# Attention stage of a Trainium2 kernel: output projections two row blocks at a time, every step's PSUM banks seeded by ScalarE, the maxima of the first three units spread by TensorE

## The chip, the cores and the metric

One NeuronCore of one Trainium2 chip. The metric is the device time of the whole program in microseconds (us), the median of three runs. TensorE (PE in the rows) multiplies, ScalarE (ACT) computes exponentials and copies, VectorE (DVE) reduces and adds, GpSimd (POOL) adds in SBUF, and SyncE (SP) issues DMAs.

## The reference, cut to what matters

Two batches of 2048 tokens of 256 features pass a recurrent layer and then the attention with experts that the change touches. Eight heads of 64 are taken in pairs, so that there are four pairs per batch.

```
x = x + rnn(layernorm(x))                       # first stage, not changed
x = x + ffn(layernorm(x))
# ffn:
q, k = x @ Wq, x @ Wk                           # 8 heads of 64
v    = sum_e wv[e] * (x @ Wv[e])                # 2 of 5 experts chosen per head
attn = softmax(q * scale @ k.T) @ v
out  = sum_e (mask_o[e] * attn) @ Wo[e]         # 2 of 5 experts, summed over heads
```

## The kernel before, in words

The function `attend` writes out the order of each engine by hand. The work is 512 steps, `STEPS`. A unit `u` (32 of them) is 512 queries of one pair of heads, and its 16 steps `j` each take 128 keys. Each engine runs the steps in blocks of two (`BLOCK`), called "block j=0, 2, ... 14" of a unit below. In a block TensorE computes

- `scores` of both steps (line 1068) into two pairs of PSUM banks, `s_pair`;
- `maximum` (line 1027): a coarse product into `mx_ps`, of a later unit. VectorE reduces it (line 912), and the largest of a unit are the shift of its softmax, which therefore must be known before the unit's first scores. `lead(g)` says how far ahead the maxima are. It grows by one in the blocks j=14 of unit 0, j=6 and j=14 of unit 1 and j=6 of unit 2, and there one more maximum is computed. There is one `mx_ps`, so the next one waits for VectorE;
- work "beside" (the table `BESIDE`), which borrows a bank of the pair that the block's first exponential has read: projections of tokens (blocks 0 and 2), the sums of the exponentials (block 4), transposes of them and of the output (block 6), and in units 17 to 24, 30 and 31 the output projection below;
- `product` of the two steps before (line 1080), exponentials times values.

The shift gets into the scores by seeding: ScalarE writes the shift, spread over the partitions as `shift_t`, into the banks (`seed`, line 1234), and the scores are accumulated on it. Where the pair's banks had held "turned" or "projected" data in the block before, the second step's banks are not seeded (`seeded`) but get the shift from a matmul with the matrix `pick` (`shifts`, line 1059): 33 steps, besides the first two steps of all.

`shift_t` comes from VectorE's `shift` (queries on the partitions, 8 numbers each) by two DMAs that SyncE issues at j=8 of the unit before: out to DRAM, and back as one row for all partitions (`spread_shift`). For unit 0 TensorE spreads it, with 8 matmuls into `mx_ps` (line 1036), and ScalarE copies it.

The output projection takes 128 token rows `f` at a time. `turn_acc` transposes 320 columns of accumulated expert outputs (line 1120: two transposes of 128 columns and one of 64), `turned_over` copies them to SBUF (lines 1259 and 1260), `project_rows` multiplies by `Wo` (line 1133: six matmuls of 256 columns), `finish` on VectorE adds the residual (line 959), and SyncE stores. Of the 32 row blocks the first 16 go beside the steps of units 17 to 24, two per unit, the next 6 beside units 30 and 31, and the last 10 (`IN_TAIL` and on) after all steps. The last four need GpSimd's `mix` of the last unit (lines 857 to 868). GpSimd also adds half of the exponentials of each step (`add_high`, line 883).

Of the kernel before, what the change touches and what calls it, by code (L numbers as in the profile page):

```python
# [488 lines left out]
CONSTS = 7  # L489
# [29 lines left out]
def turned_in(g):  # L519

    u, j = divmod(g, UNIT)
    if UNIT + 1 <= u < UNIT + 9 and j in (8, 10):
        return 2 * (u - UNIT - 1) + (j == 10)
    if u in (NU - 2, NU - 1) and j in (0, 8, 10):
        return JT + 3 * (u - NU + 2) + (0, 8, 10).index(j)
    return None


def projected_in(g):

    for lag in (BLOCK, 2 * BLOCK):
        if g >= lag and turned_in(g - lag) is not None and ((g - lag) % UNIT == 10) == (lag == 2 * BLOCK):
            return turned_in(g - lag)
    return None
# [7 lines left out]
IN_TAIL = JT + 6  # L542
# [3 lines left out]
for _g in range(0, STEPS, BLOCK):  # L546
# [6 lines left out]
    if projected_in(_g) is not None:  # L553
        _what.append(("projected", projected_in(_g)))
    if _u and _j == 6:
        _what += [("columns", _u - 1), ("rows", _u - 1)]
    if turned_in(_g) is not None:
        _what.append(("turned", turned_in(_g)))
# [9 lines left out]
def seeded(g):  # L568

    n, second = divmod(g, BLOCK)  # L570
    return n > 0 and not (second and any(what in ("turned", "projected") for what, _ in BESIDE[g - 1 - BLOCK]))


def seeds(g):
    return sum(seeded(x) for x in range(g + 1))
# [7 lines left out]
def attend(nc, dram, wq, wk, wo, ident, gates, out):  # L583
# [3 lines left out]
    with ExitStack() as ctx:  # L587
# [6 lines left out]
        def sem(name):  # L594
            return ctx.enter_context(nc.semaphore(name))
# [9 lines left out]
        pick = sb("pick", [P, P], F32R)  # L605
# [31 lines left out]
        shift_ready, shift_turned, shift_0_in, seed_in = sem("shift_ready"), sem("shift_turned"), sem("shift_0_in"), sem("seed_in")  # L637
# [35 lines left out]

        def projected_bank(f):
            return mx_ps[:, f % 2, 0:D] if tail_rows(f) else beside("projected", f)[:, 0:D]
# [19 lines left out]
        with nc.Block() as block:  # L695

            @block.sync
            def _(sp):
# [37 lines left out]
                def spread_shift(u):  # L736
# [4 lines left out]
                    sp.wait_ge(shift_out, 16 * u)  # L741
                    if u >= 2:
                        sp.wait_ge(s_full, 2 * UNIT * (u - 1))
                        sp.wait_ge(seed_in, seeds(UNIT * (u - 1) - 1))
# [12 lines left out]
                sp.dma_start(wo_sb[0:DH, 2, :], wo[2 * P:XV]).then_inc(wo_in, 16)  # L757
# [6 lines left out]
                for g in range(STEPS + 4):  # L764
# [12 lines left out]
                    if j == 8 and u < NU - 1:  # L777
                        spread_shift(u + 1)
# [5 lines left out]
                    if g + 5 < STEPS and turned_in(g + 5) is not None:  # L784
                        load_rows(turned_in(g + 5))
# [538 lines left out]
```

## Time and profile before

| | |
|---|---|
| median of 3 runs | 1659.52 us (1659.04 to 1661.0) |
| the profiled execution | 1658.3 us, its span 1656.4 us |
| TensorE matmul busy | 1534.4 us, 93% |
| ScalarE busy | 1187.1 us, 72% |
| VectorE busy | 1090.9 us, 66% |
| GpSimd busy | 1303.9 us, 79% |
| first exponential of the attention stage | at 279.76 us |
| exponentials of a block, each | 1022 ns mean |

A time between the first exponentials of two successive blocks is the length of a block. TensorE's granted clock is a share of 2.4 GHz: 1.00 is 2.4 GHz and 0.50 is 1.2 GHz.

### The profile page before, as it was taken

How to read it: one execution, taken by the hardware profiler on the slowest of the kernel's cores; microseconds unless marked ns; L12 is line 12 of the kernel's file. 1: busy time of each engine (PE TensorE's matmuls, PEld its weight loads, DVE VectorE, ACT ScalarE, POOL GpSimd, SP SyncE). 2: the span in 40 equal slices, each digit the busy share in tenths (PEclk: the TensorE clock that was granted, in tenths of full speed). 3: DMA queues.
4: the chain of work that ended last, by engine and by line, in shares of the span. 5: the costliest groups of instructions: out<-in, count | busy, mean ns of one | idle time of the engine just before them, and what ended most of it. 6: DMA issues, size and time to landing. Idle time of an engine off the chain costs nothing. (4 is left out here: it accounts for less than half of the span.)

```text
span 1656.4 us, 23767 instructions
## 1 busy us (share of the span) xinstructions
PE 1534.4 (93%) x7655; PEld 646.3 (39%) x7655; DVE 1090.9 (66%) x1530; ACT 1187.1 (72%) x1516; POOL 1303.9 (79%) x1090
## 2 busy tenths in 40 slices
PE   6987746899999999999999999999999999999997
PEld 5984412233333333333333333333333333333333
DVE  7108944666777777777777777666676667787621
ACT  2322322677888888888888887777777778888773
POOL 1005438577899999999999999888888899997774
PEclk9998976999999999999999999999999999999999
DMA  3003542112112111211122223222212221100112
GB/s 124 0 1 114 168 158 85 42 55 61 54 56 61 55 55 55 62 54 55 55 66 66 65 68 105 74 74 75 74 60 75 76 61 55 30 14 14 33 29 68
DMA packets 100822, 105.63 MB, mean 64 GB/s; under 512 B 38048, under 2 KB 78048, under 8 KB 100192
## 3 DMA queue, kind: packets, MB, share of 16 engines
q1 hardware_dynamic: 100704, 104.18, 20.7%
q8 instruction: 59, 0.97, 0.3%
q14 instruction: 59, 0.48, 0.1%
HBM read 83.58 MB, written 20.57 MB: 63 GB/s over the span
## 5 line engine op out<-in xcount | busy, mean ns | idle before, releaser
L912 DVE TENSOR_REDUCE tops<-mx_ps 128x2 f32<-128x1024 f32 x512 | 625.4, 1221 | 370.2 <-PE mx_ps L1027 369.0
L1212 ACT ACTIVATE probs<-s_ps 128x1024 f32<-128x1024 f32 x512 | 501.0, 1022 | 208.3 <-PE s_ps L1068 104.5
L883 POOL TENSOR_TENSOR sum_hi<-sum_hi,probs 128x512 f32<-128x512 f32 x448 | 575.3, 1284 | 52.5 <-ACT probs L1212 37.9
L1234 ACT ACTIVATE s_ps<-shift_t 128x1024 f32<-128x1024 f32 x477 | 482.0, 1024 | 29.8 <-DMA shift_t<-shift_dram 8.8
L1068 PE MATMUL s_ps<-q_s,k_s 64*128 64x512 f32 x2048 | 496.5, 598 | 3.5 <-ACT s_ps L1234 3.5
L1080 PE MATMUL av<-probs,v_sb 128*64 128x512 f32 x2048 | 492.7, 602 | 0.0
L1027 PE MATMUL mx_ps<-k_hi,q_hi 64*128 64x512 f32 x1024 | 300.4, 583 | 29.7 <-DVE tops L912 27.7
L940 DVE TENSOR_TENSOR sum_ps<-probs,sum_ps 128x512 f32<-128x512 f32 x416 | 287.3, 691 | 32.8 <-ACT probs L1212 13.5
L1068 PEld LDWEIGHTS s_ps<-q_s,k_s 64*128 64x128 f32 x2048 | 182.4, 186 | 151.2 <-ACT s_ps L1234 104.5
L827 POOL TENSOR_TENSOR mixed_v<-xv_c,gates 128x640 f32<-128x640 f32 x128 | 159.4, 1267 | 92.0 <-DMA xv_c<-xv_dram 90.8
L1080 PEld LDWEIGHTS av<-probs,v_sb 128*64 128x64 f32 x2048 | 133.4, 136 | 250.8 <-issue 230.4
L1027 PEld LDWEIGHTS mx_ps<-k_hi,q_hi 64*128 64x128 f32 x1024 | 96.7, 186 | 342.6 <-DVE tops L912 225.7
L857 POOL TENSOR_TENSOR mixed_o<-o_rows,chosen 128x640 f32<-128x640 f32 x128 | 158.5, 1260 | 5.6 <-ACT o_rows L1252 4.9
L199 POOL TENSOR_SCALAR xn<-x_sb,sm 128x256 f32<-128x256 f32 x32 | 42.0, 1325 | 146.7 <-DVEq L290 146.7
L1009 PE MATMUL s_ps<-xc,w_pair 128*64 128x512 f32 x480 | 118.5, 615 | 4.6
L834 POOL TENSOR_TENSOR mixed_v<-mixed_v 128x512 f32<-128x512 f32 x64 | 81.6, 1275 | 0.7
L868 POOL TENSOR_TENSOR acc<-acc,mixed_o 128x640 f32<-128x640 f32 x48 | 74.6, 1553 | 0.2
L863 POOL TENSOR_TENSOR acc<-acc,mixed_o 128x640 f32<-128x640 f32 x48 | 74.4, 1549 | 0.2
L435 ACT ACTIVATE h_t<-z,bias 128x128 f32 (+1 forms) x96 | 30.1, 364 | 59.3 <-PE z L330 57.4
L1009 PEld LDWEIGHTS s_ps<-xc,w_pair 128*64 128x64 f32 x480 | 29.7, 138 | 69.0 <-issue 37.2
L319 PE MATMUL z<-xn_t,wi_sb 128*128 (+1 forms) x384 | 52.4, 282 | 1.7 <-DVE xn_t L221 0.9
L840 POOL TENSOR_TENSOR v_sb<-mixed_v 128x256 f32<-128x256 f32 x64 | 48.8, 763 | 5.4 <-PE av L1080 1.1
(117 smaller groups left out, 1128.6 us busy)
## 6 DMA issues: line engine op xcount, KB each, us to landing
xc<-x2t_dram SPq DMA_DIRECT2D x60, 512.0 KB, 4.1
xv_c<-xv_dram SPq DMA_DIRECT2D x64, 320.0 KB, 4.4
shift_t<-shift_dram SPq DMA_DIRECT2D x31, 512.0 KB, 4.7
xv_dram<-tok_sb SPq DMA_DIRECT2D x32, 160.0 KB, 1.8
x_sb<-x SPq DMA_DIRECT2D x4, 1024.0 KB, 7.4
x_dram<-x_sb SPq DMA_DIRECT2D x8, 512.0 KB, 5.6
x2t_dram<-xn_t SPq DMA_DIRECT2D x8, 512.0 KB, 3.3
x<-x_dram SPq DMA_DIRECT2D x32, 128.0 KB, 3.8
```

Of the source, the lines that this page charges most:

```text
L827: linked(e.tensor_tensor(mixed_v[:, j], xv_c[t % 3][:, j].unsqueeze(1).to_broadcast([P, 2, E, DH]), gates[:, j0 + j, p % PAIRS * 2:p % PAI ...
L834: linked(e.tensor_tensor(m[:, :, 0:4:2, :], m[:, :, 0:4:2, :], m[:, :, 1:4:2, :], ALU.add), v_link, v_links)
L857: linked(e.tensor_tensor(mixed_o[:, j], o_rows[:, 2 * batch + j].unsqueeze(2).to_broadcast([P, 2, E, DH]), chosen[:, 2 * batch + j].unsque ...
L883: e.tensor_tensor(a, a0, x, ALU.add).then_inc(hi_added, 1)
L912: v.tensor_reduce(tops[:, u % 2, i, c, :], mx_ps[:], AX.X, ALU.max).then_inc(mx_free, 1)
L940: v.tensor_tensor(to[:], x, former, ALU.add).then_inc(lo_added, 1)
L1009: ins = mm(bank_of(key)[half, :], w_pair[p % 2][:, k, 0 if what == "k" else 1, half], tokens[:, k, :], start=(k == 0), stop=(k == DC - 1))
L1027: ins = mm(mx_ps[:, h, :], q_hi[u % SLOTS][HALVES[h], i * P:(i + 1) * P], k_hi[p % 2][HALVES[h], c * CH:(c + 1) * CH], start=True, stop=True)
L1068: mm(s_ps[2 * pair_of(g) + h], k_s[p % 2][HALVES[h], j * P:(j + 1) * P], q_s[u % SLOTS][HALVES[h], :], start=False, stop=True, skip_group_ ...
L1080: ins = mm(av[HALVES[h], :], v_sb[p % 2][:, j, h, :], probs[g % PBUF][:, h, :], start=(j == 0), stop=(j == UNIT - 1))
L1212: a(probs[g % PBUF][:], s_pair[pair_of(g)][:], ACT.Exp, scale=SCALE).then_inc(exp_done, 2)
L1234: a(s_pair[pair_of(g)][:], shift_t[u % 2][:].bitcast(F32), ACT.Copy).then_inc(seed_in, 1)
```

## The change

- Both row blocks of a unit are transposed in block j=8, in the two banks of one pair, and projected in block j=10 into the two halves of one bank. In units 30 and 31 this also happens in blocks 0 and 2, so that 8 row blocks go there and 8 are left for the end. `finish` of either row block waits until both are projected.
- Outside of the tail, each row block is transposed by four full transposes, the last being a repetition, so that the whole bank has been written. One copy of 384 columns takes the place of two, and `wo_sb` has its zeros in the other half.
- All steps from the third on are seeded by ScalarE. `pick` and `shifts` are gone. The first two steps' banks get their shift directly from 16 matmuls, 8 for each pair.
- The shifts of units 1 and 2 are spread by TensorE too: 8 matmuls beside block j=12 of the unit before, and a copy of 1024 columns on ScalarE. SyncE's DMAs for them are gone.
- GpSimd's sums over experts stay as they are.

```diff
 def turned_in(g):
     u, j = divmod(g, UNIT)
-    if UNIT + 1 <= u < UNIT + 9 and j in (8, 10):
-        return 2 * (u - UNIT - 1) + (j == 10)
-    if u in (NU - 2, NU - 1) and j in (0, 8, 10):
-        return JT + 3 * (u - NU + 2) + (0, 8, 10).index(j)
-    return None
+    n = None
+    if UNIT + 1 <= u < UNIT + 9 and j == 8:
+        n = u - UNIT - 1
+    if u in (NU - 2, NU - 1) and j in (0, 8):
+        n = JT // 2 + 2 * (u - NU + 2) + j // 8
+    return [] if n is None else [2 * n, 2 * n + 1]
...
+    return turned_in(g - BLOCK) if g >= BLOCK else []
...
-IN_TAIL = JT + 6
+IN_TAIL = JT + 8
+BY_TENSOR = 3
...
+    if _j == 12 and _u + 1 < BY_TENSOR:
+        _what += [("shift", _u + 1)] * 2
+    _what += [("turned", f) for f in turned_in(_g)]
...
-                    if j == 8 and u < NU - 1:
+                    if j == 8 and BY_TENSOR - 1 <= u < NU - 1:
                         spread_shift(u + 1)
...
-                    eng.wait_ge(rows_done, f + 1)
+                    eng.wait_ge(rows_done, f + 1 if tail_rows(f) else f - f % 2 + 2)
...
+                def spread_shift(u, banks):
+
+                    pe.wait_ge(shift_ready, u + 1)
                     for h in range(2):
                         for i in range(4):
+                            ins = mm(banks[:, h, i * P:(i + 1) * P], shift[:, u % 2, h, i:i + 1].to_broadcast([P, P]),
+                                     ident_r[:], start=(i == 0), stop=True, skip_group_check=True)
+                    return ins
...
-                    for k in range(3):
-                        w = P if k < 2 else DH
-                        ins = nc.tensor.transpose(bank[0:w, k * P:(k + 1) * P], a[:, k * P:k * P + w], ident[:])
+                    for k, at in enumerate((0, P, XV - P, XV - P)):
+                        if k < 3 or not tail_rows(f):
+                            ins = mm(bank[:, k * P:(k + 1) * P], a[:, at:at + P], ident[:], start=(k == 0), stop=True,
+                                     is_transpose=True, skip_group_check=True)
...
+                spread_shift(0, s_pair[0])
+                spread_shift(0, s_pair[1]).then_inc(shift_turned, 1)
...
                 def seed(g):
...
+                            elif what == "shift":
+                                act.wait_ge(shift_copied, of + 1)
+                            elif what == "turned":
+                                act.wait_ge(turned_out, of + 1)
+                            elif what == "projected":
+                                act.wait_ge(y_ready, of + 2)
...
+                def shift_over(u):
+                    act.wait_ge(shift_turned, u + 1)
+                    if u >= 2:
+                        act.wait_ge(seed_in, seeds(UNIT * (u - 1) - 1))
+                    a(shift_t[u % 2][:], shift_banks(u)[:], ACT.Copy).then_inc(shift_copied, 1)
...
-                    a(acc_t[f % 2][:, 0:2, :], bank[:, 0:2 * P].rearrange("p (c n) -> p c n", c=2), ACT.Copy)
-                    a(acc_t[f % 2][0:DH, 2, :], bank[0:DH, 2 * P:3 * P], ACT.Copy).then_inc(turned_out, 1)
+                    a(acc_t[f % 2][:], bank[:, 0:3 * P].rearrange("p (c n) -> p c n", c=3), ACT.Copy).then_inc(turned_out, 1)
```

On TensorE, from block j=8 of unit 18, in the kernel before (`acc_in` is a row block's expert outputs, `wo_sb` the output weights, `mx_ps` a maximum, `av` the products):

```order
L1120 MATMUL s_ps<-ident,acc_in 128x128 x2
L1120 MATMUL s_ps<-ident,acc_in 64x128
L1080 MATMUL av<-probs,v_sb 64x512 x4
L1027 MATMUL mx_ps<-k_hi,q_hi 128x512 x2
L1068 MATMUL s_ps<-q_s,k_s 128x512 x2
L1059 MATMUL s_ps<-shift_t,pick 128x512 x2
L1068 MATMUL s_ps<-q_s,k_s 128x512 x2
L1027 MATMUL mx_ps<-k_hi,q_hi 128x512 x2
L1133 MATMUL s_ps<-wo_sb,acc_t 64x256 x6
L1120 MATMUL s_ps<-ident,acc_in 128x128 x2
L1120 MATMUL s_ps<-ident,acc_in 64x128
L1080 MATMUL av<-probs,v_sb 64x512 x4
```

The same place on TensorE in the changed kernel:

```order
L1072 MATMUL s_ps<-ident,acc_in 128x128 x8
L1032 MATMUL av<-probs,v_sb 64x512 x4
L999 MATMUL mx_ps<-k_hi,q_hi 128x512 x2
L1020 MATMUL s_ps<-q_s,k_s 128x512 x4
L999 MATMUL mx_ps<-k_hi,q_hi 128x512 x2
L1086 MATMUL s_ps<-wo_sb,acc_t 64x256 x12
L1032 MATMUL av<-probs,v_sb 64x512 x4
```

Both row blocks' transposes now stand in block 8 and both projections in block 10, and the shift matmul between the scores is gone; so are those of the blocks j=12 and j=0, and the second projection of block 14, which are not in these rows.

On ScalarE, from the exponentials of block j=8 of unit 18, in the kernel before (`acc_t` is the transposed row block, `s_ps<-shift_t` a seed):

```order
L1212 ACTIVATE probs<-s_ps 128x1024 x2
L1234 ACTIVATE s_ps<-shift_t 128x1024
L1259 ACTIVATE acc_t<-s_ps 128x256
L1260 ACTIVATE acc_t<-s_ps 64x128
L1212 ACTIVATE probs<-s_ps 128x1024 x2
L1234 ACTIVATE s_ps<-shift_t 128x1024
L1259 ACTIVATE acc_t<-s_ps 128x256
L1260 ACTIVATE acc_t<-s_ps 64x128
L1212 ACTIVATE probs<-s_ps 128x1024 x2
L1234 ACTIVATE s_ps<-shift_t 128x1024 x2
```

The same place on ScalarE in the changed kernel:

```order
L1169 ACTIVATE probs<-s_ps 128x1024 x2
L1197 ACTIVATE s_ps<-shift_t 128x1024
L1228 ACTIVATE acc_t<-s_ps 128x384 x2
L1197 ACTIVATE s_ps<-shift_t 128x1024
L1169 ACTIVATE probs<-s_ps 128x1024 x2
L1197 ACTIVATE s_ps<-shift_t 128x1024 x2
```

Between the exponentials of block 8 and of block 10 ScalarE now has two copies and two seeds, and in block 10 a second seed that waits for VectorE's `finish` of both row blocks.

On ScalarE in unit 0 of the changed kernel, from the exponentials of block j=12 on, the copy of unit 1's shift stands between two seeds:

```order
L1169 ACTIVATE probs<-s_ps 128x1024 x2
L1197 ACTIVATE s_ps<-shift_t 128x1024
L1203 ACTIVATE shift_t<-s_ps 128x1024
L1197 ACTIVATE s_ps<-shift_t 128x1024
L1169 ACTIVATE probs<-s_ps 128x1024 x2
L1197 ACTIVATE s_ps<-shift_t 128x1024 x2
```

In the kernel before, this place has the two seeds alone, and the DMAs of `spread_shift` write `shift_t`.

## Rows read from the trace of the kernel before

**Rows 1.** The page, part 1: busy time of each engine
```profile
...
PE 1534.4 (93%) x7655; PEld 646.3 (39%) x7655; DVE 1090.9 (66%) x1530; ACT 1187.1 (72%) x1516; POOL 1303.9 (79%) x1090
...
```

**Rows 2.** Timeline of ScalarE, 440 to 520 us (start, us, engine, line)
```profile
...
478.05 1.94 ACT L1212 ACTIVATE probs<-s_ps 128x1024 f32<-128x1024 f32 x2 [0.66 <-PE s_ps L1068]
...
483.50 1.94 ACT L1212 ACTIVATE probs<-s_ps 128x1024 f32<-128x1024 f32 x2 [0.74 <-PE s_ps L1068]
...
487.86 1.94 ACT L1212 ACTIVATE probs<-s_ps 128x1024 f32<-128x1024 f32 x2 [0.41 <-issue]
...
```

**Rows 3.** Timeline of ScalarE, 1141 to 1170 us
```profile
...
1145.38 1.94 ACT L1212 ACTIVATE probs<-s_ps 128x1024 f32<-128x1024 f32 x2 [0.74 <-PE s_ps L1068]
...
1148.32 0.37 ACT L1259 ACTIVATE acc_t<-s_ps 128x256 f32<-128x256 f32 x1
...
1150.29 2.12 ACT L1212 ACTIVATE probs<-s_ps 128x1024 f32<-128x1024 f32 x2 [1.45 <-issue]
...
1166.90 2.12 ACT L1212 ACTIVATE probs<-s_ps 128x1024 f32<-128x1024 f32 x2 [2.70 <-PE s_ps L1068]
...
```

**Rows 4.** Timeline of TensorE, 1141 to 1170 us
```profile
...
1144.24 1.88 PE L1068 MATMUL s_ps<-q_s,k_s 64*128 64x512 f32 x8
...
1146.46 0.55 PE L1120 MATMUL s_ps<-ident,acc_in 128*128 128x128 f32 x3
...
1149.15 1.02 PE L1068 MATMUL s_ps<-q_s,k_s 64*128 64x512 f32 x4
...
1151.42 1.52 PE L1133 MATMUL s_ps<-wo_sb,acc_t 128*64 128x256 f32 x12
...
```

**Rows 5.** Timeline of VectorE, 1141 to 1170 us
```profile
...
1153.02 0.41 DVE L959 TENSOR_TENSOR y<-s_ps,x 128x256 f32<-128x256 f32 x1
...
```

**Rows 6.** Timeline of ScalarE, 205 to 335 us
```profile
...
314.17 1.94 ACT L1212 ACTIVATE probs<-s_ps 128x1024 f32<-128x1024 f32 x2 [0.40 <-issue]
...
326.93 1.97 ACT L1234 ACTIVATE s_ps<-shift_t 128x1024 f32<-128x1024 f32 x2 [6.46 <-DMA shift_t<-shift_dram]
...
```

**Rows 7.** Timeline of the SyncE queue, 205 to 335 us
```profile
...
321.37 0.33 SPq L745 DMA_DIRECT2D shift_t<-shift_dram  x1
...
```

**Rows 8.** Timeline of ScalarE, 333 to 425 us
```profile
...
336.94 1.94 ACT L1212 ACTIVATE probs<-s_ps 128x1024 f32<-128x1024 f32 x2 [0.37 <-issue]
...
348.37 1.94 ACT L1212 ACTIVATE probs<-s_ps 128x1024 f32<-128x1024 f32 x2 [0.67 <-PE s_ps L1068]
...
356.04 1.94 ACT L1212 ACTIVATE probs<-s_ps 128x1024 f32<-128x1024 f32 x2 [1.45 <-PE s_ps L1068]
...
369.11 1.94 ACT L1212 ACTIVATE probs<-s_ps 128x1024 f32<-128x1024 f32 x2 [0.41 <-issue]
...
377.39 1.94 ACT L1212 ACTIVATE probs<-s_ps 128x1024 f32<-128x1024 f32 x2 [2.01 <-issue]
...
383.54 1.94 ACT L1212 ACTIVATE probs<-s_ps 128x1024 f32<-128x1024 f32 x2 [0.37 <-issue]
...
```

**Rows 9.** Stretches of 2 us (PE, PEld, DVE, ACT, POOL busy; granted clock; DMA)
```profile
...
349.00:351.00 2.00, 0.34 (x4) 0.00 (x0) 1.90 (x3) 1.97 (x3) 2.00 (x2) 1.00 0.00 0
...
374.00:376.00 2.00, 2.00 (x8) 0.83 (x6) 0.20 (x1) 1.38 (x2) 1.81 (x2) 0.50 0.00 0
...
```

**Rows 10.** Timeline of TensorE, 205 to 335 us
```profile
...
271.53 1.94 PE L1036 MATMUL mx_ps<-ident_r,shift 128*128 128x128 f32 x8 [1.64 <-DVE shift L919]
...
```

**Rows 11.** Timeline of TensorE, 1612 us to the end
```profile
...
1628.41 2.81 PE L1133 MATMUL mx_ps<-wo_sb,acc_t 128*64 128x256 f32 x24
1631.15 0.55 PE L1120 MATMUL s_ps<-ident,acc 128*128 128x128 f32 x3
...
1633.87 0.55 PE L1120 MATMUL s_ps<-ident,acc 128*128 128x128 f32 x3
...
```

**Rows 12.** Timeline of GpSimd, 1612 us to the end
```profile
...
1639.24 1.53 POOL L868 TENSOR_TENSOR acc<-acc,mixed_o 128x640 f32<-128x640 f32 x1
...
```

More of the change, by code:

```diff
@@ L565, in pair_of @@
     return (n + second) % 2
-def seeded(g):
-    n, second = divmod(g, BLOCK)
-    return n > 0 and not (second and any(what in ("turned", "projected") for what, _ in BESIDE[g - 1 - BLOCK]))
 def seeds(g):
-    return sum(seeded(x) for x in range(g + 1))
+    return g - 1
 def summed(g):
@@ L672, in turned_bank, with shift_banks @@
             return s_ps[2 + f % 2] if tail_rows(f) else beside("turned", f)
+        def shift_banks(u):
+            return s_pair[next(pair_of(g) for g in BESIDE if ("shift", u) in BESIDE[g])] if u else s_pair[1]
         def projected_bank(f):
-            return mx_ps[:, f % 2, 0:D] if tail_rows(f) else beside("projected", f)[:, 0:D]
+            if tail_rows(f):
+                return mx_ps[:, f % 2, 0:D]
+            return beside("projected", f - f % 2)[:, f % 2 * D:(f % 2 + 1) * D]
         def x_chunk(key):
@@ L799, in _ @@
                 e.memset(ones[:], 1.0).then_inc(consts, 1)
[L800 to L809 removed]
+                e.memset(wo_sb[0:DH, 2, :], 0.0).then_inc(consts, 1)
                 v_links, o_links = [0], [0]
@@ L964, in _ @@
                     u, j = divmod(g, UNIT)
-                    if g and projected_in(g - BLOCK) is not None:
-                        finish(projected_in(g - BLOCK))
+                    for f in projected_in(g - BLOCK) if g else ():
+                        finish(f)
                     if j == 8 and u:
@@ L1132, in project_rows @@
                         for half in HALVES:
-                            ins = mm(bank[half, :], acc_t[f % 2][:, k, half], wo_sb[:, k, :], start=(k == 0), stop=(k == 2))
+                            ins = mm(bank[half, :], acc_t[f % 2][:, k, half], wo_sb[:, k, :],
+                                     start=(k == 0 and (tail_rows(f) or f % 2 == 0)), stop=(k == 2), skip_group_check=True)
                     ins.then_inc(rows_done, 1)
@@ L1158, in _ @@
                     for step in (g, g + 1):
-                        if not seeded(step):
-                            shifts(step)
                         scores(step)
@@ L1163, in _ @@
                         maximum(m)
-                    for n, (what, of) in enumerate(BESIDE[g]):
-                        first_read(g, n)
+                    for n, (what, of) in enumerate(dict.fromkeys(BESIDE[g])):
+                        first_read(g, 1 if what == "shift" else n)
                         if what == "projection":
@@ L1274, in _ @@
                         seed(g + BLOCK)
-                    for what, of in BESIDE[g]:
+                    for what, of in dict.fromkeys(BESIDE[g]):
                         if what == "projection":
@@ L1281, in _ @@
                             rows_over(of)
+                        elif what == "shift":
+                            shift_over(of)
                         elif what == "turned":
                             turned_over(of)
-                    if g + BLOCK < STEPS and seeded(g + BLOCK + 1):
+                    if g + BLOCK + 1 < STEPS:
                         seed(g + BLOCK + 1)
```

112 lines of the change are left out of this document (28 added, 84 removed).

## The prediction

> **What bounds the kernel now.** I read the page first, for who is busy: TensorE is 93% busy by its matmul rows [rows 1]. The timelines then show why a block takes as long as it does. In the steady state a block with nothing beside it takes 4.36 us (487.86 less 483.50), and the one with eight transposes, of the sums and of the output, 5.45 us (483.50 less 478.05) [rows 2]. ScalarE's exponentials in these wait for TensorE's scores or for nothing that is shown, by 0.4 to 0.7 us. So from unit 3 on TensorE sets the pace while maxima are computed, and what TensorE is given or spared beside the steps moves the end. ScalarE matters where it makes a seed late, since the scores wait for it.
>
> Three places differ. In the first units the blocks are longer: 22.77 us pass from the exponentials of block j=12 of unit 0 to those of block j=2 of unit 1 (314.17 to 336.94), because unit 1's first seeds waited 6.46 us for the DMA of the shift [rows 6, 8]. That DMA was issued only at 321.37, when the one before it had landed [rows 7]. In the last two units no maxima are left in most blocks, and blocks come down to a chain of exponential, seed and scores. After the last step there is a serial tail of ten row blocks, each 2.72 us (1633.87 less 1631.15) [rows 11].
>
> **Units 17 to 24 (eight times).** From block j=8 to the next unit's block 0 the kernel before takes 21.52 us (1145.38 to 1166.90), of which block 8, with three transposes, takes 4.91 [rows 3]. After the change block 8 has eight full transposes, as the block of 5.45 us has [rows 2]. Block 10 has two projections. A projection costs 1.37 us: 24 matmuls took 2.74 (1628.41 to 1631.15), and a row block has twelve of these records [rows 11]. With about 0.1 us in which TensorE waits for the block's first exponential (my estimate), block 10 takes 4.36 + 2.74 + 0.1 = 7.2 us. Blocks 12 and 14 become plain, 4.36 each. The sum is 21.37 us, 0.15 less than before.
>
> What a removed pair of shift matmuls costs on the path is small: with it, scores to projection is 2.27 us (1149.15 to 1151.42), and without it, scores to transposes is 2.22 (1144.24 to 1146.46), so 0.05 us [rows 4]. So I price them by the stretch, and they are in the sum above. The Trainium skill, "TensorE: Matmul & The Clock Gate", section "Back-to-back issue gap", puts a 512-column matmul at about 216 ns behind the one ahead; by that the 33 removed steps would give back an estimated 7 us, which the rows do not bear out but which I keep as a rival.
>
> I take 0.15 us less per unit, 1.2 us in all. The bounds: 0.4 less per unit (3 us) if the transposes in one shape pack better than three of mixed widths, and 0.2 more (1.6 us) if ScalarE is late, as follows.
>
> **Where ScalarE could be late.** In block 8 it now has two exponentials (1.94 [rows 2]), a seed (1.0, half of the 1.97 for two [rows 6]), two copies of 384 columns (one of 256 takes 0.37 [rows 3]; I estimate 0.47 each), and a seed (1.0): 4.9 us, or 5.1 with a wait for its own copy of some 0.2. TensorE begins the next scores about 1.1 us before the exponentials that read them, and the second step's 0.7 later (estimates), so the second seed is wanted at 5.45 − 1.1 + 0.7 = 5.05 after the block began. It is on time or 0.1 late. In block 10 the second seed waits for both `finish`. Projections begin 1.13 us after the exponentials (1151.42 less 1150.29) [rows 3, 4] and end 2.8 later, at 3.95. Two `finish` of 0.41 end at 4.85 [rows 5], the seed at 6.0. From the transposes at 1146.46 to the next scores at 1149.15 are 2.69 us, with 0.5 of transposes, so products and a maximum are 2.2 [rows 4]. TensorE comes to the scores that need this seed at 1.13 + 2.74 + 2.2 + 0.7 = 6.8. It is hidden with 0.8 us to spare. What is queued behind the waiting seed on ScalarE is the next block's exponentials, due at 7.2. With that cover gone (a residual row or an output buffer that comes late), every us beyond 0.8 is lost. VectorE waits for nothing new meanwhile; the maximum behind it is computed after the products.
>
> **The last two units and the tail.** Each of units 30 and 31 gets one more row block, 0.5 for transposes and 1.37 for the projection. Eight full transposes in place of three put 0.57 on block 8 and on block 0. In block 0 ScalarE also copies the output (512 columns, about 0.6), which makes it the slower one by 0.3. Two seeds more for the second steps are hidden under the projections. In unit 31 the projection of block 14, which stood ahead of the last products, goes to block 10, and a wait or two for exponentials go with it (estimate 0.3). I get +2.5 us for unit 30 and +1.9 for unit 31. The tail has two row blocks fewer, 2 × 2.72 = 5.4 [rows 11], and one copy instead of two saves 0.05 in each of the others: −5.7. The tail cannot be held up by GpSimd: its last mix ends at 1640.77 (1639.24 + 1.53) [rows 12]. With two row blocks fewer the transposes at 1631.15 are those of row block 26, and row block 30, the first that needs this mix, comes four periods of 2.67 later, at 1641.8. That leaves 1.0 us, and mix and transposes follow the same last sums. Net −1.3 us. Bounds: +1 if ScalarE binds in four blocks instead of two, −3 if the last two units hide the copies.
>
> **The start.** The first shift is spread by 16 matmuls instead of 8. Eight took 1.94 us, at the lower clock [rows 10], so TensorE is 1.8 us longer there; but the next maxima no longer wait for ScalarE's copy (1.0), and four shift matmuls of 512 columns at the lower clock go, for which I estimate 1.6 by the same columns per us. I take −0.8 us (0 to −2.5, the clock included).
>
> **Units 0 to 2.** The spread of unit 1's shift is ready for TensorE in time: its last maximum is reduced two blocks before. Eight of these matmuls at the full clock are half of 1.94, 1.0 us, with the wait for the exponential 1.1. The copy takes 1.0 on ScalarE and leaves the second seed at most 0.1 late. So block 12 is 5.55 us. Block 14 has the extra maximum, which costs 2.2 us (7.67 from 348.37 to 356.04, against 5.45 for a block j=6 without it [rows 2, 8]): 6.55. Block 0 with a projection is 6.15 (383.54 less 377.39) [rows 8]. Together 18.25 for the 22.77 of before: −4.5. For unit 2 the DMA wait was nearly hidden: block 14 took 8.28 us (369.11 to 377.39) [rows 8], 1.7 more than 6.55, and I put these down to the clock. After the wait for the extra maximum TensorE ran at 0.50, 1.2 GHz [rows 9], whereas after the same wait at 349 to 351 it stayed at 1.00. So the spread in block 12 costs 1.2 there, and 1.7 come back if the clock stays up. Which way it goes at each of the two boundaries I can't tell from two cases, one of each sort, and take one fall for the two: −4.5 − 0.5 + 1.7 = −3.3 us. Bounds −5.0 (none) and −1.6 (both).
>
> **The sum.** −1.2 − 1.3 − 0.8 − 3.3 = −6.6 us. Against the profiled execution, 1658.3 us (span 1656.4), that is 1651.7; its median stood 1.2 us above that execution, so I forecast 1652.9 us.
>
> **The rivals.**
> - The pairing costs in ten units: ScalarE's second seeds after two copies, in blocks 8 and, at the end, 0, come 0.3 to 0.5 us late instead of 0.1. Twelve such blocks give +4 to +5, and the time is 1657 to 1658.5, within or near 0.2% of before. For it: ScalarE's work in block 8 fills the time to 0.05 us. Against it: where ScalarE has one copy of 512 columns, in the block of 5.45 us, its exponentials still wait 0.74 us for TensorE [rows 2]. Chance 0.2.
> - The first units gain little: the clock falls after both extra maxima, and again in the blocks j=6. Then 1656. Chance 0.08.
> - The other side, slower: the second seed after a double projection, which waits for VectorE's second `finish`, comes 2 us later than I have it, since a residual row or an output buffer is late. Of these 0.8 are covered. Twelve such blocks then cost 1.2 each, 14 us, and the time is 1667. It decides from 1.6 us late on, where twelve times 0.8 eat the gain and 3.3 us more. ScalarE takes its queue in order: the Trainium skill, "PSUM — Partial Sum Buffer", section "Engine vs sequencer instructions", calls its queue strictly first in, first out, so the exponentials would stand behind that seed. Against it: `finish` follows the projection by 0.1 us [rows 4, 5]. Chance 0.07.
> - The removed shift matmuls are worth 0.2 us each: 33 of them 5 us more than I count, 1647.5 us. For it: each has as many columns as a scores matmul. Against it: the stretch of 2.27 [rows 4]. Chance 0.07.
>
> The likeliest has 0.58, with a range of its own of 1649.5 to 1656. For 8 in 10 I take 1648.5 to 1658. A measurement of this kernel tells about 0.2%, 3.3 us, from no change. Faster by more than that holds most of the likeliest, the clock's case in part and the last one: 0.70; within 0.22; slower 0.08.
>
> **What would show it.** In units 17 to 24 the exponentials of block 8 and of block 10 lie 5.5 and 7.2 us apart, those of blocks 12 and 14 4.36, and a unit takes 44.4 us. The scores' rows after block 8 wait at most 0.1 for a seed, and no seed after `finish` makes exponentials wait. Unit 1's first exponential comes 12.1 us after that of unit 0's block 12, with no DMA as releaser of a seed. The tail has 8 row blocks of 2.7 us. I would be wrong by a seed that waits for `y`, by blocks 0 and 8 above 5.8 us, or by a tail whose transposes wait for GpSimd.

## The result, and the profile after

| | before | after |
|---|---|---|
| median | 1659.52 us (1659.04 to 1661.0) | 1651.05 us (1648.76 to 1655.12) |
| profiled execution, its span | 1658.3, 1656.4 us | 1648.76, 1646.9 us |

The ratio is 0.995 (95%: 0.9935 to 0.9966): the changed kernel is faster by 0.5%. These medians are each of five executions (the table of the kernel before says three runs). The five of the changed kernel lie further apart, over 6.4 us, than the five of the kernel before, over 2.0. Both profiled executions are quicker than their medians, by 1.2 and by 2.3 us. The spans differ by 9.5 us, and I first split these by section. The first border is the start of TensorE's spread of unit 0's shift, the others are the first exponentials of a block each time:

| section | before | after | difference | predicted |
|---|---|---|---|---|
| up to the spread of unit 0's shift, nothing of which is changed | 271.53 | 269.29 | −2.24 | none |
| from there to the exponentials of unit 0, j=2 | 15.45 | 15.46 | 0 | −0.8 |
| units 0 (from j=2) to 2 | 133.06 | 131.32 | −1.7 | −3.3 |
| units 3 to 16 | 566.95 | 566.94 | 0 | 0 |
| units 17 to 24 | 358.37 | 355.46 | −2.9 | −1.2 |
| units 25 to 29 | 196.74 | 196.72 | 0 | 0 |
| units 30, 31 and the tail | 114.35 | 111.69 | −2.7 | −1.3 |

The first row is a difference between executions, not of the kernels: in the ten traces of this case the same part takes 269.29 to 275.99 us. The medians carry this too, so I read what a part of the change is worth from the sections behind it. The change is worth 7.3 us in these two executions, where I had −6.6. One execution of the last but one experiment was in a slow state, at 1987.4 us with a mean granted clock of 0.74, and is left out of its median.

The page of the changed kernel, part 1, against [rows 1]: TensorE has lost 8 us of matmul rows, ScalarE has gained 29, with 33 seeds more.

```profile
PE 1526.4 (93%) x7633; PEld 644.4 (39%) x7633; DVE 1098.3 (67%) x1530; ACT 1216.5 (74%) x1519; POOL 1303.4 (79%) x1085
```

Block 8 and block 10 of unit 20, timeline of ScalarE after, against [rows 3]. L1228 is a copy of a transposed row block, L1197 a seed, L948 `finish`:

```profile
1143.17 0.85 ACT L1228 ACTIVATE acc_t<-s_ps 128x384 f32<-128x384 f32 x2
1144.19 1.03 ACT L1197 ACTIVATE s_ps<-shift_t 128x1024 f32<-128x1024 f32 x1 [0.17 <-ACT acc_t L1228]
1145.69 1.94 ACT L1169 ACTIVATE probs<-s_ps 128x1024 f32<-128x1024 f32 x2 [0.47 <-PE s_ps L1020]
...
1150.46 1.03 ACT L1197 ACTIVATE s_ps<-shift_t 128x1024 f32<-128x1024 f32 x1 [1.77 <-DVE y L948]
1152.70 1.94 ACT L1169 ACTIVATE probs<-s_ps 128x1024 f32<-128x1024 f32 x2 [1.22 <-PE s_ps L1020]
1157.05 1.94 ACT L1169 ACTIVATE probs<-s_ps 128x1024 f32<-128x1024 f32 x2 [0.41 <-issue]
```

Block 10 lasts 7.01 us (1152.70 less 1145.69) and block 12 is plain with 4.35. The two copies are on time: after them and the seed, exponentials still wait 0.47 us for TensorE. The seed that waits 1.77 us for `finish` delays nothing, for behind it the exponentials wait another 1.22 us for scores. TensorE in the same place, against [rows 4], has no wait in it:

```profile
1144.54 1.88 PE L1020 MATMUL s_ps<-q_s,k_s 64*128 64x512 f32 x8
1146.76 2.81 PE L1086 MATMUL s_ps<-wo_sb,acc_t 128*64 128x256 f32 x24
1149.40 1.89 PE L1032 MATMUL av<-probs,v_sb 128*64 128x512 f32 x8
1151.56 1.88 PE L1020 MATMUL s_ps<-q_s,k_s 64*128 64x512 f32 x8
```

The two projections take 2.64 us (1149.40 less 1146.76).

The first boundary, timeline of ScalarE after, against [rows 6]. No seed waits for a DMA; L1203 is the copy of unit 1's shift:

```profile
311.94 1.94 ACT L1169 ACTIVATE probs<-s_ps 128x1024 f32<-128x1024 f32 x2 [0.41 <-issue]
...
314.88 1.01 ACT L1203 ACTIVATE shift_t<-s_ps 128x1024 fp32r<-128x1024 f32 x1
316.05 1.03 ACT L1197 ACTIVATE s_ps<-shift_t 128x1024 f32<-128x1024 f32 x1 [0.17 <-ACT shift_t L1203]
317.41 2.00 ACT L1169 ACTIVATE probs<-s_ps 128x1024 f32<-128x1024 f32 x2 [0.33 <-PE s_ps L1020]
...
325.69 1.94 ACT L1169 ACTIVATE probs<-s_ps 128x1024 f32<-128x1024 f32 x2 [4.28 <-issue]
```

Block 12 takes 5.47 us. Block 14 takes 8.28, 1.7 more than the 6.55 I had. From block 12 of unit 0 to block 2 of unit 1 it is 19.90 us, where it was 22.77 before and 18.25 in the prediction without a fall of the clock. TensorE's timeline, and stretches with the granted clock (the column after the five engines), say why:

```profile
313.02 1.11 PE L1008 MATMUL s_ps<-ident_r,shift 128*128 128x128 f32 x8
...
320.27 0.57 PE L999 MATMUL mx_ps<-k_hi,q_hi 64*128 64x512 f32 x2 [1.78 <-DVE tops L901]
320.77 3.51 PE L1032 MATMUL av<-probs,v_sb 128*64 128x512 f32 x8
```

```profile
318.00:320.00 2.00, 0.49 (x4) 0.00 (x0) 1.90 (x3) 1.97 (x3) 1.49 (x2) 1.00 0.00 0
...
322.00:324.00 2.00, 2.00 (x6) 0.24 (x2) 0.11 (x1) 0.00 (x0) 2.00 (x3) 0.50 0.00 0
```

TensorE waits 1.78 us for VectorE to free `mx_ps`, and then runs its eight products at 0.50, 1.2 GHz: 3.51 us instead of 1.94. The same happens in block j=6 of unit 1, which takes 9.32 us, where before it took 7.67 with the clock up [rows 8, 9]. In block 14 of unit 1, on the other hand, the clock stayed up (6.65 us), where before it fell.

In the kernel before, the clock fell behind the extra maximum of block 14 of unit 0 as well, which [rows 9] does not show. A stretch of the kernel before:

```profile
322.00:324.00 2.00, 2.00 (x8) 0.47 (x6) 1.16 (x1) 0.00 (x0) 0.00 (x0) 0.58 0.33 25
```

The tail after, timeline of TensorE, against [rows 11]. Its period is 2.67 us (1631.19 less 1628.52 in the starts of the projections):

```profile
1627.30 0.55 PE L1072 MATMUL s_ps<-ident,acc 128*128 128x128 f32 x3
1628.52 1.52 PE L1086 MATMUL mx_ps<-wo_sb,acc_t 128*64 128x256 f32 x12 [0.67 <-ACT acc_t L1228]
...
1631.19 1.52 PE L1086 MATMUL mx_ps<-wo_sb,acc_t 128*64 128x256 f32 x12 [0.67 <-ACT acc_t L1228]
...
1637.97 0.55 PE L1072 MATMUL s_ps<-ident,acc 128*128 128x128 f32 x3
```

GpSimd's last `mix`, against [rows 12], ends at 1636.93, 1.04 us before the transposes at 1637.97 that read it:

```profile
1635.39 1.54 POOL L857 TENSOR_TENSOR acc<-acc,mixed_o 128x640 f32<-128x640 f32 x1
```

### The profile page after: what moved, and what is told of

It is laid out like the page before. It is cut to its first block and busy times, and to the rows that moved or that the text cites. A ratio compares the mean times of both kernels' runs of the same rounds, so it can differ in the third digit from the quotient of the medians.

```text
span 1646.9 us, 23717 instructions
## 1 busy us (share of the span) xinstructions
PE 1526.4 (93%) x7633; PEld 644.4 (39%) x7633; DVE 1098.3 (67%) x1530; ACT 1216.5 (74%) x1519; POOL 1303.4 (79%) x1085
## 5 line engine op out<-in xcount | busy, mean ns | idle before, releaser
L1197 ACT ACTIVATE s_ps<-shift_t 128x1024 f32<-128x1024 f32 x510 | 515.4, 1024 | 44.5 <-DVE y L948 19.2
L1020 PE MATMUL s_ps<-q_s,k_s 64*128 64x512 f32 x2048 | 489.8, 596 | 1.6 <-ACT s_ps L1197 1.6
L999 PE MATMUL mx_ps<-k_hi,q_hi 64*128 64x512 f32 x1024 | 294.1, 570 | 28.8 <-DVE tops L901 27.7
```

The costliest lines, as they stand in the source:

```text
L999: ins = mm(mx_ps[:, h, :], q_hi[u % SLOTS][HALVES[h], i * P:(i + 1) * P], k_hi[p % 2][HALVES[h], c * CH:(c + 1) * CH], start=True, stop=True)
L1020: mm(s_ps[2 * pair_of(g) + h], k_s[p % 2][HALVES[h], j * P:(j + 1) * P], q_s[u % SLOTS][HALVES[h], :], start=False, stop=True, skip_group_ ...
L1197: a(s_pair[pair_of(g)][:], shift_t[u % 2][:].bitcast(F32), ACT.Copy).then_inc(seed_in, 1)
```

## The experiments

Each kernel was timed in turn with the kernel before, in two groups of four. The median of the kernel before was 1659.5 us beside the first four kernels and 1658.23 us beside the last four. The ratios are to the kernel before and differ by up to 0.1% from the quotients of the medians. The changed kernel's 1651.05 us was taken apart from both groups.

### The shifts of units 1 and 2 by DMA again

```diff
-BY_TENSOR = 3
+BY_TENSOR = 1
...
-                    sp.wait_ge(seed_in, seeds(UNIT * (u - 1) - 1))
+                    if u >= 2:
+                        sp.wait_ge(seed_in, seeds(UNIT * (u - 1) - 1))
```

> The changed kernel with one part undone: the shifts of units 1 and 2 go through DRAM by SyncE's DMAs again, as before. Theory (the DMA's latency held the first seeds of unit 1): the wait of some 6 us for the DMA returns at unit 1's first seed and a lower clock after it, so that the exponentials of unit 0's block 12 to unit 1's block 2 take 22 to 23 us instead of the 19.9 of the changed kernel; unit 2 gains the 1.1 us that its spread costs. Time 1652.5 to 1655, that is 2 to 4 us above the changed kernel's 1651.05. Rival (this part gave nothing, since the clock falls after the extra maximum in any case): within 1 us of 1651.

Measured: 1653.88 us, ratio 0.9965 (0.9949 to 0.9982), 2.8 us above the changed kernel. From j=2 of unit 0 to unit 1 it is 43.19 us instead of 40.95, and unit 1 takes 48.34 instead of 47.72, together 2.9. ScalarE, at the first boundary:

```profile
317.45 1.94 ACT L1170 ACTIVATE probs<-s_ps 128x1024 f32<-128x1024 f32 x2 [0.41 <-issue]
325.82 1.97 ACT L1198 ACTIVATE s_ps<-shift_t 128x1024 f32<-128x1024 f32 x2 [6.43 <-DMA shift_t<-shift_dram]
329.10 1.02 ACT L1170 ACTIVATE probs<-s_ps 128x1024 f32<-128x1024 f32 x1 [1.30 <-issue]
```

The wait for the DMA of [rows 6] is back, 6.43 us, and block 14 takes 11.65. So the spread by TensorE does take this wait away. From block 12 of unit 0 to block 2 of unit 1 it is 23.42 us instead of 19.90 (22 to 23 expected), 3.5 more. At the second boundary, where the wait was nearly hidden, it is 17.57 instead of 18.26, so the DMAs are 0.7 us cheaper there. Over both boundaries the spread brings 2.9 us (2.86 in the sections), since the waits for `mx_ps` and the clock's falls behind them remain.

### The seeds alone

The kernel before with a seed by ScalarE on every step from the third on. Nothing is paired or moved. A row block turned alone does not write its whole bank, so some scores miss their shift and the output is not the reference's.

```diff
 def seeded(g):
-    return n > 0 and not (second and any(what in ("turned", "projected") for what, _ in BESIDE[g - 1 - BLOCK]))
+    return n > 0
...
+                            elif what == "turned":
+                                act.wait_ge(turned_out, of + 1)
+                            elif what == "projected":
+                                act.wait_ge(y_ready, of + 1)
```

> The kernel before with one part alone: ScalarE seeds all steps from the third on, so 33 pairs of shift matmuls are gone from TensorE, and 33 seeds of 1.02 us are added on ScalarE. Row blocks are turned and projected one at a time, as before. Since such a row block doesn't write its whole bank, the accumulation flags leave part of the scores of the step after without its shift, so the output isn't the reference's. Theory (a shift pair costs 0.05 to 0.13 us on the path, by the length of the blocks): units 17 to 24 go from 44.59 to about 44.35 us, 2 to 3 us in all with the last two units, 1656.5 to 1658. Rival (a pair is worth its columns, 0.2 us): 7 us less, 1652.5. Second rival (the seed that waits for the residual add is late in blocks 10 and 14): no gain or some us more than 1659.5.

Measured: 1656.83 us, ratio 0.9989 (0.9976 to 1.0002), which does not tell it from the kernel before; the sections do. Units 17 to 24 take 356.69 us instead of 358.37. In unit 20 block 10 goes from 6.41 to 6.35, block 12 from 4.48 to 4.35 and block 0 from 6.19 to 6.14: 0.24 us for three steps, 0.08 each. In the changed kernel the same units take 355.46, so that pairing adds 1.2 to the 1.7 us of the seeds. ScalarE at blocks 10 and 12:

```profile
1152.54 1.03 ACT L1238 ACTIVATE s_ps<-shift_t 128x1024 f32<-128x1024 f32 x1 [0.17 <-ACT acc_t L1264]
1155.07 1.94 ACT L1212 ACTIVATE probs<-s_ps 128x1024 f32<-128x1024 f32 x2 [1.51 <-PE s_ps L1068]
...
1159.42 1.94 ACT L1212 ACTIVATE probs<-s_ps 128x1024 f32<-128x1024 f32 x2 [0.41 <-issue]
```

The added seed at 1152.54 ends 1.51 us before its exponentials begin: ScalarE had room for it. The rival of 0.2 us a step falls, and so does the one in which the seed behind `finish` is late.

### Two pairs of row blocks back into the tail

```diff
-    if u in (NU - 2, NU - 1) and j in (0, 8):
-        n = JT // 2 + 2 * (u - NU + 2) + j // 8
+    if u in (NU - 2, NU - 1) and j == 8:
+        n = JT // 2 + u - NU + 2
...
-IN_TAIL = JT + 8
+IN_TAIL = JT + 4
```

> The changed kernel with the row blocks of blocks 0 and 2 of the last two units moved to the tail: 12 row blocks at the end instead of 8. Theory: each costs 2.67 us in the tail, 10.7 for four, and beside the steps a pair costs 1.1 in block 0 and 2.7 (unit 30) or 2.3 (unit 31) in block 2, 3.6 to 3.8, so 7.4 for four. The kernel gets 3 to 3.5 us slower, 1654.5. Rival (the work beside the steps is the dearer one, since ScalarE sets the pace there): faster, 1649.

Measured: 1655.23 us, ratio 0.9975 (0.9961 to 0.999). Unit 30 takes 3.8 us less than in the changed kernel (39.79) and unit 31, to its last block, 3.5 less (35.26); from there to the end it takes 10.7 more (39.97 instead of 29.3). Net +3.3 (3 to 3.5 expected). The profiled execution stands 2.7 us above its median: units 3 to 16 take 4.1 us more, around a wait of 2.51 us for VectorE in unit 12 with a fall of the clock behind it, where nothing was edited. So a pair of row blocks costs 5.3 us in the tail (half of 10.7) and 3.5 to 3.8 beside the steps, and moving one pair gains 1.5 to 1.8.

### The extra maxima moved

The changed kernel with the four extra maxima in blocks 0 and 2 of units 1 and 2, each computed after the work beside, so that VectorE has reduced the maximum before it by then.

```diff
 def lead(g):
-    return (min(g, 8) + 1) // 2 + min(max(g - 8, 0) // 8, 4)
+    return (min(g, 8) + 1) // 2 + sum(g > x for x in (17, 19, 33, 35))
...
-                    for m in maxima_in(g + 1):
+                    for m in maxima_in(g + 1)[:1]:
                         maximum(m)
                     ...
+                    for m in maxima_in(g + 1)[1:]:
+                        maximum(m)
```

> The changed kernel with the four extra maxima of units 0 to 2 moved: from the blocks 14, 6, 14 and 6 to the blocks 0 and 2 of units 1 and 2, where TensorE has a projection of 1.8 us to do, and there the extra maximum stands behind the projection. Nothing is left out. Theory (an extra maximum costs 2.2 us because TensorE waits 1.8 to 1.9 us for VectorE to free the one buffer, and the clock falls after some of these waits): each then costs about 0.5 us, so 6.8 us are saved, and 1.7 for each fall that no longer comes, two of them in the profiled run: 1640.5 to 1645. The runs should also lie closer together, as the falls made them differ. Rival (VectorE is the bound of a block with three maxima wherever it stands): only the difference between 6.15 and the three-maxima chain of 6.3 us counts and the gain is the same or larger. Rival on the other side (blocks 0 and 2 become longer by 2 us as well): no gain, 1651.

Measured: 1645.45 us, ratio 0.9907 (0.989 to 0.9923), 5.6 us below the changed kernel. From j=2 of unit 0 to unit 3 it takes 121.51 us instead of 131.32: 9.8 less in the profiled execution, which has one wait of 1.94 us for VectorE with a fall of the clock at 1439, where nothing was edited. TensorE and the clock at the place of the 1.78 us:

```profile
321.65 1.94 PE L1032 MATMUL av<-probs,v_sb 128*64 128x512 f32 x8
323.52 0.51 PE L999 MATMUL mx_ps<-k_hi,q_hi 64*128 64x512 f32 x2
323.86 1.97 PE L1020 MATMUL s_ps<-q_s,k_s 64*128 64x512 f32 x8
```

```profile
322.00:324.00 2.00, 2.00 (x12) 0.72 (x10) 1.45 (x2) 1.97 (x3) 2.00 (x2) 1.00 0.00 0
```

No wait, and a clock of 1.00. Block 14 of unit 0 comes down from 8.28 to 4.37 us, block 6 of unit 1 from 9.32 to 5.45, block 14 of unit 1 from 6.65 to 4.36 and block 6 of unit 2 from 7.66 to 5.45. Blocks 0 and 2, where the maxima now are, pay only 0.6 to 0.8 each, a little more than the 0.5 expected. The median is 0.5 us above the expected range. Nor do the executions lie closer together, as expected: they span 6.0 us (1640.72 to 1646.67). So the four blocks were bound by the one buffer `mx_ps` and by the clock that falls behind its wait, once the DMA's wait had gone.

### `finish` made later

VectorE adds the residual row blocks three more times for each pair, into an array `pad` that nobody reads, ahead of `finish`.

```diff
                 def finish(f):
+                    if not tail_rows(f):
+                        for _ in range(1 + f % 2):
+                            v.tensor_tensor(pad[:, f % 2 + _], projected_bank(f), x1[f % 2][:], ALU.add)
```

> The changed kernel with the residual adds of paired row blocks made later: VectorE computes three such sums of 256 columns more for each pair, into a buffer that nobody reads, so that the second residual add is done 1.0 to 1.1 us later. Theory (the second seed of a block with two projections is ready about 0.7 to 0.8 us before the scores that need it): 0.3 us are lost in each of twelve blocks, 3 to 4 us in all, 1654 to 1655.5, and a block with two projections takes 7.3 to 7.4 us instead of 7.02. Rival (nothing covers it): 12 to 13 us, 1664. Rival (it is hidden whatever it takes, since ScalarE is idle there): no difference.

Measured: 1652.44 us, ratio 0.9967 (0.9952 to 0.9982), not told apart from the changed kernel's 0.995 (0.9935 to 0.9966). ScalarE in unit 20:

```profile
1148.14 1.94 ACT L1173 ACTIVATE probs<-s_ps 128x1024 f32<-128x1024 f32 x2 [0.47 <-PE s_ps L1024]
...
1153.90 1.03 ACT L1201 ACTIVATE s_ps<-shift_t 128x1024 f32<-128x1024 f32 x1 [2.77 <-DMA shift_t<-shift_dram]
1155.15 2.11 ACT L1173 ACTIVATE probs<-s_ps 128x1024 f32<-128x1024 f32 x2 [0.22 <-PE s_ps L1024]
1159.63 1.97 ACT L1173 ACTIVATE probs<-s_ps 128x1024 f32<-128x1024 f32 x2 [0.36 <-issue]
```

The seed starts 5.76 us after the block's first exponential, where it was 4.77 in the changed kernel: 0.99 us later (the row names a DMA, but this seed reads no shift that is still to come: what it waits for is `finish`, as VectorE's timeline shows, which ends at 1153.83):

```profile
1153.41 0.42 DVE L952 TENSOR_TENSOR y<-s_ps,x 128x256 f32<-128x256 f32 x1
```

Block 10 is still 7.01 us, block 12 has 4.47 instead of 4.35, in all eight units. So of 0.99 us some 0.87 were covered, which bears out the 0.8 of the prediction, and 0.12 came through. That is 1.0 us over units 17 to 24 (356.45 instead of 355.46). In units 30 and 31, without maxima, 0.45 came through in each, 0.4 of it in block 12, which takes 4.70 instead of 4.30. Together this is 1.9 us, where 3 to 4 were expected from 0.3 in each of twelve blocks. Neither rival holds: it is not hidden whatever it takes, and most of it is covered.

### The shift of unit 2 by DMA, with the maxima moved

```diff
-BY_TENSOR = 3
+BY_TENSOR = 2
```

> The kernel with the moved maxima, with the shift of unit 2 sent through DRAM by DMA again and only units 0 and 1 spread by TensorE. Theory: the spread costs 1.1 us in block 12 of unit 1, and the DMAs take about 14 us from the reduced shift to their landing, about as long as from there to the first seeds of unit 2, so that a wait of 0 to 1.5 us comes for the 1.1 saved: within 1.5 us of 1645.4. Rival (with shorter blocks the DMA's wait is exposed in full and the clock falls after it): 3 to 5 us slower.

Measured: 1644.17 us, ratio 0.9912 (0.9899 to 0.9925), beside 0.9907 for the kernel with the maxima moved: no difference. Its profiled execution takes 1.2 us longer in unit 1 and 0.9 in unit 2. ScalarE at the second boundary:

```profile
368.61 1.97 ACT L1199 ACTIVATE s_ps<-shift_t 128x1024 f32<-128x1024 f32 x2 [2.01 <-DMA shift_t<-shift_dram]
```

With the maxima out of the way the DMA shows by 2.01 us, and the clock falls behind it (0.58 in the stretch 370 to 372). The 2.1 us of the two units are already net of the 1.1 us that the spread cost in block 12 (5.47 to 4.35). So the second spread was worth 2.1 us in this pair of executions, which the medians don't show. Beside the maxima at their old places it had cost 0.7.

### The maxima moved in the kernel before

The same edit in the kernel before the change.

> The kernel before with nothing but the four extra maxima moved, from the blocks 14, 6, 14, 6 to the blocks 0 and 2 of units 1 and 2 behind the projections. Theory (in the kernel before, the first seeds of unit 1 and nearly those of unit 2 wait for the DMA, which doesn't come earlier by this): the gain at the two boundaries is lost to the DMA's wait, 1.7 us each remain for the two blocks 6, and some of the clock's falls go: 1654 to 1657, a gain of 3 to 5 us, whereas the same move gave the changed kernel 5.6 us. Rival (the two parts are independent): the same 5.6 us, 1654 or less.

Measured: 1656.12 us, the median of eleven executions, ratio 0.9985 (0.9975 to 0.9996): inside the 1654 to 1657 expected, but 2.1 below the kernel before timed beside it, where the same move took 5.6 us from the changed kernel. The profiled execution is the longest of the eleven, 1661.98 us, 3.1 of it by the part up to the spread (274.61 for 271.53). From j=2 of unit 0 to unit 3 it takes 133.15 us, the kernel before 133.06: in this execution nothing is gained there. ScalarE at the first boundary:

```profile
321.80 1.94 ACT L1214 ACTIVATE probs<-s_ps 128x1024 f32<-128x1024 f32 x2 [0.41 <-issue]
330.11 1.97 ACT L1236 ACTIVATE s_ps<-shift_t 128x1024 f32<-128x1024 f32 x2 [6.37 <-DMA shift_t<-shift_dram]
```

The wait for the DMA is as long as before. The two blocks j=6 take 5.45 us, 2.2 less each, but block 14 of unit 0 grows to 11.59 and the blocks j=0 of units 1 and 2 grow to 7.93 and 8.51 us. The moved maxima are worth 9.8 us of the section with TensorE's spread and 0 without it in the profiled executions, and 5.6 and 2.1 us by the medians. Each of the two waits hides part of what the removal of the other brings.

### The first maximum of unit 1 between the two spreads

The kernel with the maxima moved, with one further edit at the start.

```diff
                 spread_shift(0, s_pair[0])
+                maximum(UNIT)
                 spread_shift(0, s_pair[1]).then_inc(shift_turned, 1)
                 for g in range(0, STEPS, BLOCK):
-                    for m in maxima_in(g):
+                    for m in maxima_in(g)[not g:]:
                         maximum(m)
```

> The kernel with the moved maxima, with the first maximum of unit 1 computed between the two spreads of unit 0's shift instead of behind them. Theory (at the start the maxima chain of TensorE and VectorE through one buffer is what bounds the first blocks, so the 16 matmuls of 3.6 us delay it, and the gain forecast there was eaten by that): VectorE reduces during the second spread, and the third block's exponentials come 1.3 to 1.8 us earlier after the first spread, 1643.5 to 1644.5. Rival (the scores' matmuls at the lower clock bound the start): no difference from 1645.4.

Measured: 1642.5 us, ratio 0.9898 (0.988 to 0.9916), 0.990 of the kernel before. TensorE at the start of the stage, first in the changed kernel, then in this one:

```profile
269.29 3.64 PE L1008 MATMUL s_ps<-ident_r,shift 128*128 128x128 f32 x16 [1.63 <-DVE shift L908]
272.86 0.79 PE L999 MATMUL mx_ps<-k_hi,q_hi 64*128 64x512 f32 x2
274.98 0.80 PE L999 MATMUL mx_ps<-k_hi,q_hi 64*128 64x512 f32 x2 [1.32 <-DVE tops L901]
275.57 3.62 PE L1020 MATMUL s_ps<-q_s,k_s 64*128 64x512 f32 x8
```

```profile
275.99 1.94 PE L1008 MATMUL s_ps<-ident_r,shift 128*128 128x128 f32 x8 [1.63 <-DVE shift L908]
277.86 0.79 PE L999 MATMUL mx_ps<-k_hi,q_hi 64*128 64x512 f32 x2
278.58 1.97 PE L1008 MATMUL s_ps<-ident_r,shift 128*128 128x128 f32 x8
280.48 0.79 PE L999 MATMUL mx_ps<-k_hi,q_hi 64*128 64x512 f32 x2
281.07 3.61 PE L1020 MATMUL s_ps<-q_s,k_s 64*128 64x512 f32 x8
```

VectorE reduces the first maximum while TensorE spreads the second half, and the wait of 1.32 us is gone. The first exponentials come 7.12 us after the spread's start, 1.2 earlier than in the kernel with the maxima moved (8.32), but the block they begin is 0.65 us longer (7.58 for 6.93). From the spread to the exponentials of j=2 it is 14.70 us (275.99 to 290.69), 0.55 less than in that kernel (15.25), 0.76 less than in the changed kernel (15.46), and less than half of the 1.3 to 1.8 expected. The direction is as the theory has it, the size is not. By the medians, it is the fastest kernel of all; that it beats the kernel with the maxima moved isn't shown, since their intervals overlap, and the 2.95 us between the medians is more than the rows show for this edit.

## Why the prediction was right, and where it was not

The forecast was 1652.9 us and the median is 1651.05. Most mechanisms were as said, one term was not, and several sizes were off. By its terms:

- **Units 17 to 24** (−1.2 predicted, −2.9 measured). Blocks 8 to 14 were to be 5.45, 7.2, 4.36 and 4.36, and are 5.45, 7.02, 4.35 and 4.35. A unit is 0.40 us shorter (44.59 to 44.19), not 0.15, though two of the eight take 0.3 more. Of the 0.25 us between them 0.2 is mostly block 10: the 0.1 us for the wait before the projections is not there, and they take 2.64 instead of 2.74. The other 0.05 is block 0 (6.19 to 6.14), where shift matmuls went that I had left out. The removed shift matmuls cost 0.08 a step, where I had read 0.05 from one stretch. The Trainium skill, "TensorE: Matmul & The Clock Gate", section "Back-to-back issue gap", puts the isolated gap of a 512-column matmul at about 216 ns, and says that this over-counts in a stream. By that gap, once for the two matmuls of a step, which start together, it would be an estimated 0.65 us a unit. The seeds alone brought 0.24, so the measurement goes against that estimate: a pair removed from between two others gave back less than its own columns.
- **The second seeds.** Neither of the two rivals came: blocks 8 are not late (exponentials wait 0.47 us for TensorE), and the seed behind `finish` was ready with time to spare. I had its cover at 0.8 us, and the kernel with `finish` made later shows about 0.87. The rival that makes this kernel slower needed `finish` 1.6 us late; with 0.99 us late, 0.12 us of a block was lost in units 17 to 24.
- **Units 30 and 31** (+2.5 and +1.9 predicted). Measured are +1.6, and +1.5 (3.07 more to the last block, 1.61 less from its exponentials to the last sums, 5.85 to 4.24). The 0.3 us for ScalarE in block 0, with the copy of the output, did not come: it takes 5.45 us, as block 8 of unit 20 does. And blocks 12 and 14 of unit 30 fell from 4.48 and 5.49 to 4.30 and 4.33, 1.3 us together, against 3.0 more in blocks 0, 2, 8 and 10.
- **The tail** (−5.7 predicted). From the last sums to the end it is 25.06 us instead of 30.78, −5.7, at 2.67 us a row block, with GpSimd 1.04 us ahead where I had 1.0.
- **Units 0 to 2** (−3.3 predicted, −1.7 measured). The wait for the DMA went as said, and block 12 is 5.47 for 5.55. One fall of the clock costs some 1.65 us (9.32 less 7.67, and 8.28 less 6.65), as I had it. The two boundaries brought 2.9 and 0.5 us (22.77 to 19.90, 18.78 to 18.26), with one fall between them, as forecast. But I counted none in the blocks j=6, and block 6 of unit 1 had one. It is 1.65 us, the whole miss, and a part of the rival that has the clock fall again in the blocks j=6. The prediction went by two waits, one with a fall and one without; the trace of before held four, with falls behind both in blocks 14 and behind neither in blocks 6. Which of the four blocks have one changes between kernels with the same order there: the first three experiments had one in block 6 of unit 1 or 2, or in both. The kernel with `finish` late has the changed kernel's order in these units and had one fall alone, in block 6 of unit 2. What was shown is the condition: where the waits of 1.78 us and more for `mx_ps` and those for a DMA had both gone, there was none from j=2 of unit 0 to unit 3, though two waits of 1.32 us for `mx_ps` remained there. What decides it at a given wait stays open.
- **The start** (−0.8 predicted, 0 measured in this pair). This is the step that failed, by its term of 1.6 us for the four shift matmuls. The 16 matmuls are 1.70 us longer than the 8 (3.64 less 1.94), and the wait of 1.11 us for ScalarE's copy is gone, as said. So the next maximum starts 3.57 us after the spread's start, instead of 3.06. TensorE in the kernel before, at the scores of unit 0's first block:

```profile
277.29 0.63 PE L1059 MATMUL s_ps<-shift_t,pick 64*128 64x512 f32 x2
277.72 1.91 PE L1068 MATMUL s_ps<-q_s,k_s 64*128 64x512 f32 x4
278.64 1.41 PE L1059 MATMUL s_ps<-shift_t,pick 64*128 64x512 f32 x2
279.85 1.78 PE L1068 MATMUL s_ps<-q_s,k_s 64*128 64x512 f32 x4
```

  The two shift matmuls of a step run side by side, and the scores start 0.43 us behind the first two (277.29 to 277.72). I had added up all four, one behind the other. Two pairs are 0.86 us by this row, and from the shift matmuls' start to the end of the scores it is 4.34 us before (to 281.63) and 3.62 after (275.57 to 279.19), 0.7 less. Of these 0.4 are seen at the first exponentials (2.04 us from the scores' start, where it was 2.47 from the shift matmuls') and 0.5 at those of j=2. With 0.86 in place of 1.6 the terms (+1.70, −1.11, −0.86) come to −0.3, an estimate that fits the other traces: the section takes 15.44 to 15.65 us in the three with the start of before, and 15.18 to 15.46 in the six with the changed one. The two maxima ahead of the scores stand one round of `mx_ps` (2.12 us) apart in both kernels.

The terms that were too small (units 17 to 24, and the last two) and those that were too large (units 0 to 2, and the start) nearly cancel: the sum is right to 0.7 us (−6.6 for −7.3) partly by that, which is luck.

## What to carry to other kernels

- A wait that is removed may leave another directly behind it. Here the DMA's 6.4 us went, and what stood there was the wait for a single PSUM buffer, with a clock that falls behind it. In the profiled executions units 0 to 2 took 11.5 us less (133.06 to 121.51) when both had gone, 1.7 less without the first and no less without the second; by the medians the second alone was worth 2.1 us, and 5.6 once the first had gone.
- Give a buffer's second use in a block to the place where its reader has had time, behind other TensorE work, rather than next to the first use. It costs 0.6 to 0.8 us there instead of 2.2 to 3.9.
- Price a matmul that disappears from a stretch by the same stretch without it, and not by its columns, and look in the rows whether two matmuls run side by side before adding them up.
- A median of whole executions can move by more than the edit does: the part up to the spread alone, which no edit touched, varied by 6.7 us. Compare sections.

## What the runs showed of the hardware

- Six traces (before, changed, and the experiments one, two, three and five) have the four extra maxima at their old places. TensorE waits there 1.78 to 1.90 us for VectorE 24 times, at full clock, and behind twelve of these waits the clock fell to 0.50. It is not a matter of the kernel's order alone: behind the 1.78 us in block 14 of unit 0 it fell in the changed kernel (8.28 us) and stayed at 1.00 in the kernel with `finish` late (6.65 us), whose order is the same there. Behind the waits of 1.32 us in blocks 2 and 4 of unit 0, in all ten traces, it never fell. Each fall cost some 1.65 us, about as much as the wait.
- In the 64-row shift matmuls of one step, the two halves start together and the next matmuls follow 0.43 us later (277.29 to 277.72, at a granted clock of 0.50), not twice that.
- ScalarE's wait for its own preceding copy is 0.17 us, in the rows shown here where a seed follows it (1144.19, 316.05, 1152.54). It cost nothing here, since TensorE was later.
- Two copies of 384 columns in a row take 0.85 us, where one of 256 and one of 64 partitions by 128 took 0.37 and 0.26.
